# A fused four-layer kernel on one core: loads reordered, setup products in column tiles, separate slot tables for the first and last pair

**Profiler page.** The page is one execution under the profiler, slowest core; times in us unless marked ns, Lnnn a source line. Parts: engine busy times, 40 slices in busy tenths (PEclk is TensorE's granted clock), DMA queues, the critical chain, the costliest instruction groups (busy, mean ns, idle before and its releaser), DMA issues.

```text
span 1017.0 us, 18363 instructions
## 1 busy us (share of the span) xinstructions
PE 919.1 (90%) x5892; PEld 698.2 (69%) x5892; DVE 763.1 (75%) x2374; ACT 735.1 (72%) x1904; POOL 242.2 (24%) x239
## 2 busy tenths in 40 slices
PE   7887787999899989998999989998999899988986
PEld 5685655677677767776767767776767676766665
DVE  5276567888878987988888987888788887775432
ACT  1303466897879787987789787978798778977652
POOL 3022221232223140232223221413123222220100
PEclk9579888999999999999999999999999999999998
DMA  9701736282635545363637364554537272737300
GB/s 263 203 1 58 171 112 163 87 196 87 166 105 140 153 119 134 125 156 115 161 104 187 100 141 129 127 139 129 141 120 171 90 182 79 178 112 173 108 1 21
DMA packets 128313, 130.88 MB, mean 129 GB/s; under 512 B 16681, under 2 KB 121897, under 8 KB 125113
## 3 DMA queue, kind: packets, MB, share of 16 engines
q1 hardware_dynamic: 95834, 110.64, 41.6%
q10 hardware_dynamic: 32384, 19.08, 6.5%
HBM read 112.61 MB, written 17.07 MB: 128 GB/s over the span
## 4 chain that ended last, share of the span: by engine, by line
PE 55%; DVE 20%; ACT 16%; issue 7%; DMA 1%; POOL 1%; SPq 0%; DVEq 0%; ACTq 0%; POOLq 0%
PE ff_ps L1259 8%; PE PT_ps L1285 7%; PE ctx_ps L1306 5%; PE G L1065 5%; DVE bias L865 5%; ACT Pr L1008 4%; PE ff_ps L1240 4%; PE G L1140 3%; ACT L1008 3%; PE G L1073 3%; PE scores_ps L1268 3%; PE scores_ps L1271 3%; PE ff_ps L1226 3%; ACT PT L1021 2%; PE G L1136 2%
## 5 line engine op out<-in xcount | busy, mean ns | idle before, releaser
L1008 ACT ACTIVATE Pr<-bias,nmax 128x256 f32<-128x256 f32 x512 | 256.0, 503 | 148.0 <-DVE nmax L865 121.4
L865 DVE CUSTOM_DVE_ANT_0 bias<-scores_ps,bias 128x256 f32<-128x256 f32 x512 | 195.7, 419 | 74.1 <-issue 43.8
L1285 PE MATMUL PT_ps<-ident,Pr 128*128 128x128 f32 x1024 | 159.8, 279 | 11.0 <-ACT PT L1021 10.7
L1285 PEld LDWEIGHTS PT_ps<-ident,Pr 128*128 128x128 f32 x1024 | 117.1, 141 | 45.8 <-issue 29.7
L1021 ACT ACTIVATE PT<-PT_ps 128x512 f32<-128x512 f32 x256 | 148.3, 579 | 0.2 <-PE PT_ps L1285 0.2
L512 POOL TENSOR_TENSOR rstd<-var,half_neg 128x2 f32<-128x2 f32 (+1 forms) x64 | 40.3, 629 | 412.7 <-DVE var L637 245.1
L1240 PE MATMUL ff_ps<-ctxT,w 128*128 128x256 f32 x480 | 116.0, 385 | 7.9 <-ACT ffT L995 7.0
L1259 PE MATMUL ff_ps<-w,ffT 128*128 128x256 f32 x480 | 112.9, 384 | 0.0
L1268 PE MATMUL scores_ps<-mask_add,identb 128*128 128x512 bf16 x256 | 98.5, 385 | 4.7 <-issue 4.3
L1240 PEld LDWEIGHTS ff_ps<-ctxT,w 128*128 128x128 f32 x480 | 86.5, 190 | 21.2 <-ACT ffT L995 11.0
L1271 PE MATMUL scores_ps<-k_stack,q_stack 96*128 96x256 bf16 x512 | 99.5, 275 | 0.0
(11 more groups left out here) (212 smaller groups left out, 1745.9 us busy)
## 6 DMA issues: line engine op xcount, KB each, us to landing
bias<-in_fside_Bx16xSxS_dram SPq DMA_DIRECT2D x256, 256.0 KB, 3.1
part_dram<-front ACTq DMA_DIRECT2D x32, 384.0 KB, 3.0
q_stack<-part_dram SPq DMA_DIRECT2D x16, 384.0 KB, 4.5
k_stack<-part_dram SPq DMA_DIRECT2D x16, 384.0 KB, 7.8
F<-in_x_dram SPq DMA_DIRECT2D x16, 256.0 KB, 3.6
ada<-rows_dram SPq DMA_DIRECT2D x16, 256.0 KB, 5.4
q_stack<-part_dram SPq DMA_DIRECT2D x16, 256.0 KB, 5.3
k_stack<-part_dram SPq DMA_DIRECT2D x16, 256.0 KB, 8.5
```

Source lines behind the costliest of these rows:

```text
L865: nc.vector.tensor_tensor_reduce(out=t, in0=SP_[:, n % 2, q * S:(q + 1) * S], in1=t, scale=-1.0, scalar=BIG, op0=ALU.add, op1=ALU.min, acc ...
L1008: ins = nc.scalar.activation(Pr[:, n % PR, q, :], bias[:, n // CH % RING, 2 * (n % CH) + q, :], ACT.Exp, bias=nmax[:, n, q:q + 1], scale=-1.0,
L1285: ins = pe.transpose(TP[:, m % 2, c * S + q * P:c * S + (q + 1) * P], Pr[:, m % PR, q, c * P:(c + 1) * P], ident[:, :])
```

**Timings so far.**

- three timed runs, median: 1016.0 us (1015.59 to 1019.38)
- profiled execution: own time, span: 1018.89 us, 1017.0 us
- busy share of PE, DVE, ACT, POOL: 90%, 75%, 72%, 24%
- chain that ended last: PE 55%, DVE 20%, ACT 16%, issue 7%
- first head's score on PE: at 115.70 us
- granted clock, 0 to 20, 20 to 40, 40 to 60, 60 to 80, 80 to 100, 100 to 120 us: 1.00, 0.71, 0.50, 0.85, 1.00, 0.76
- granted clock, 160 to 500 and 500 to 900 us: 0.99, 1.00
- PE busy, 160 to 500 and 500 to 900 us: 315.00 of 340 us, 375.97 of 400 us
- PE busy, 980 to 1000 us: 14.09 of 20 us

**Task.**

```python
# L0: stencil on each 256x256 sequence
df = -gradv_Af + gradvv_Bf * 0.5
x = maximum(f + df * dt, 0.0)
# L1: adapter, expert chosen per sequence
hidden = gelu(x @ down_W.T + down_b)
hidden = where(valid, hidden @ expert_W[idx].T + expert_b[idx], hidden) + domain_emb[idx]
x = layer_norm(hidden @ up_W.T + up_b + x)
# L2: conditioned block; its small net
h = silu(noise_encoding(t) @ W1 + b1)
h = h @ W2 + b2
scale, shift = h @ Wsc + bsc, h @ Wsh + bsh
out = silu(scale * _layer_norm(x, gamma, beta) + shift) @ W_in + b_in
out = silu(scale * _layer_norm(out, gamma, beta) + shift) @ W_out + b_out
x = out + x
# L3: attention block; its small net
scale, shift = split(silu(sin_emb(timestep)) @ W_ada + b_ada)
x = ln(x) * (1.0 + scale) + shift
probs = softmax(where(src_mask, -inf, (q / 4) @ k.T + attention_bias))   # 16 heads of 16
x = x + (probs @ v) @ Wo + bo
h = ln(x) * g2 + beta2
return x + gelu2(h @ W1 + b1) @ W2 + b2
```

**Patch.**

- Loads are issued in another order and partly from ACT's queue, and the single semaphores over all grids and over all small-net weights become one per grid or per net.
- The products of the index matrix (`s_sel`), of the second layer of the small net (`s_h2`) and of the last one (`s_cond`) write four groups of 32 PSUM partitions, with 128 to 512 columns moving; `s_h2` and `s_cond` are then copied and transposed back.
- The clears of `etab` and of the padding move from POOL to DVE, and the halving of the grids from DVE to ACT.
- The slot table gets overriding tables for the first pair and for the last pair, and its own entries for the pairs between change too.
- `WARM` keeps two of its seven places.
- The last sequence's feed-forward has its own buffer (in `q_stack`), and its first step no longer waits for the last product of the sequence ahead.

```diff
-AT = {..., "x4": (26, 42), "ctx_spread": (15, 36), "inv5": (20, 42), "x5b": (22, 45),
-      "w2": ((31, 33, 34, 34), (47, 48, 48, 49)), "out": (35, 50), "store": (42, 51), "l0": (4, 17), ...}
+AT = {..., "x4": (21, 43), "ctx_spread": (16, 41), "inv5": (21, 43), "x5b": (38, 49),
+      "w2": ((31, 33, 33, 34), (47, 48, 49, 51)), "out": (35, 51), "store": (46, 52), "l0": (4, 17), ...}
+AT_FIRST = {"s_trig": (1, 1), "s_onehot": (2, 2), "s_grid": (1, 1), "s_h1": (1, 1), "s_h2": (5, 5), "s_h2t": (6, 6),
+            "s_sel": (2, 2), "s_cond": (10, 10), "s_condt": (11, 11), ..., "l0": (2, 18), "x1": (3, 21), ...}
+AT_LAST = {"ctx_spread": (15, 40), "ctx": (20, 36), ..., "hn": (23, 40), "hn_turn": (24, 50), "hT": (23, 41),
+           "x5b": (38, 70), "w1": ((25, 26, 28, 29), (50, 52, 52, 55)), ...,
+           "w2": ((31, 34, 44, 46), (60, 60, 61, 61)), "out": (79, 88), "store": (78, 89)}
-WARM = {"begin": 50, ("w_in", 0): 14, ("avg1", 0): 8, ("l0", 1): 10, ("x3_turn", 0): 14, ("q", 0): 8, "scores": 24}
+WARM = {"begin": 50, ("w_in", 0): 8}
...
+        end_ffT = qs[:, 0:H * S].bitcast(F32).rearrange("p (f n) -> p f n", f=FB)
...
+        def slot(step, j, b):
+            return (AT_FIRST if j == 0 and step in AT_FIRST else AT_LAST if j == PAIRS - 1 and step in AT_LAST else AT)[step][b]
...
-            for dst, src in ((gB2, grid("L0_cond_B_grid", 2)), (gA0, grid("L0_cond_A_grid", 0)),
-                             (gB1, grid("L0_cond_B_grid", 1)), (gA1, grid("L0_cond_A_grid", 1)),
-                             (gB0, grid("L0_cond_B_grid", 0))):
-                sp.dma_start(dst[:, :, :], src).then_inc(g_loaded, 16)
+            for dst, src, loaded in ((gA0, grid("L0_cond_A_grid", 0), gA0_in), (gB1, grid("L0_cond_B_grid", 1), gB1_in),
+                                     (gA1, grid("L0_cond_A_grid", 1), gA1_in), (gB2, grid("L0_cond_B_grid", 2), gB2_in),
+                                     (gB0, grid("L0_cond_B_grid", 0), gB0_in)):
+                sp.dma_start(dst[:, :, :], src).then_inc(loaded, 16)
...
-                    dve.wait_ge(g_loaded, 7 * 16)
...
+                    dve.wait_ge(halves, 3)
...
-                            pe.matmul(TP[0:B, c % 2, :], one_v[:, :], etab[:, c * 512:(c + 1) * 512],
-                                      start=True, stop=True).then_inc(sel_mm, 1)
...
+                        for t in range(4):
+                            ins = pe.matmul(TP[t * TILE:(t + 1) * TILE, k, :], one_v[:, :],
+                                            etab[:, (4 * k + t) * 512:(4 * k + t + 1) * 512], start=True, stop=True)
...
-                    for m in range(4):
-                        for c in range(4):
-                            ins = pe.matmul(FP[:, m * B:(m + 1) * B], cW2[:, c, m * P:(m + 1) * P], h1[:, c, :],
+                    for c in range(4):
+                        for m in range(4):
+                            ins = pe.matmul(FP[m * TILE:(m + 1) * TILE, 0:P], h1[:, c, :], cW2[:, c, m * P:(m + 1) * P],
                                             start=(c == 0), stop=(c == 3))
...
-                    if ends(j, b):
-                        act.wait_ge(w2_mm, 2 * j + b)
-                    elif m > 0:
+                    if m > 0 and not ends(j, b):
                         act.wait_ge(ff_ok, (2 * j + b) * STEPS + m)
```

More of the change, by code:

```diff
@@ L322, in bank, with ff_at @@
             return END_W1[m] if step == "w1" else {"ctx": GF[0], "wo": GF[1], "hn": SB[0]}[step]
+        def ff_at(j, b):
+            return end_ffT if ends(j, b) else ffT
         def tanh_at(j, b, m):
@@ L356, in run, with seqs, pieces @@
                 back(PAIRS - 1, n + SLOTS)
-        def seqs(step, n):
-            return [b for b in range(2) if AT[step][b] == n]
+        def slot(step, j, b):
+            return (AT_FIRST if j == 0 and step in AT_FIRST else AT_LAST if j == PAIRS - 1 and step in AT_LAST else AT)[step][b]
+        def seqs(step, j, n):
+            return [b for b in range(2) if slot(step, j, b) == n]
         def once(step, j, n):
-            return j == 0 and AT[step][0] == n
-        def pieces(step, n):
-            return [(b, m) for b in range(2) for m in range(len(AT[step][b])) if AT[step][b][m] == n]
+            return j == 0 and AT_FIRST[step][0] == n
+        def pieces(step, j, n):
+            return [(b, m) for b in range(2) for m in range(len(slot(step, j, b))) if slot(step, j, b)[m] == n]
         def later(j):
@@ L454, in _ @@
[L454 to L460, removed]
@@ L461, in _ @@
-            load_front(0, 1)
[L462 to L470, removed]
@@ new lines, in _ @@
+            for dst, src in ((cW2, mat("L2_cond_W2")), (cb2[:, :], i["L2_cond_b2"])):
+                sp.dma_start(dst, src).then_inc(c2_loaded, 16)
+            for dst, src in ((cWsc[:, :, :], mat("L2_cond_Wsc")), (cWsh, mat("L2_cond_Wsh")),
+                             (cWada[:, :, :], mat("L3_cond_W_ada")), (cb[:, 0:2], i["L2_cond_bsc"]),
+                             (cb[:, 2:4], i["L2_cond_bsh"]), (cb[:, 4:8], i["L3_cond_b_ada"])):
+                sp.dma_start(dst, src).then_inc(c3_loaded, 16)
@@ new lines, in _ @@
+            load_front(0, 1)
+            for dst, name in ((ln_g, "L1_cond_ln_gamma"), (ln_b, "L1_cond_ln_beta")):
+                sp.dma_start(dst[:, :], i[name].partition_broadcast(P)).then_inc(norm_loaded, 16)
+            for dst, name in ((gammaT, "gammaT"), (betaT, "betaT")):
+                sp.dma_start(dst[:, :, :], mat(name)).then_inc(norm_loaded, 16)
+            load_mask(0)
+            for dst, name in ((w_in, "L2_cond_W_in"), (w_out, "L2_cond_W_out")):
+                sp.dma_start(dst[:, :, :], mat(name)).then_inc(film_loaded, 16)
@@ L516, in inv @@
                     inv_std(var[:, b, 0:m], rstd[:, b, 0:m], var_ok[b], rstd_ok[b], 4 * j + k + 1)
-                for b in seqs("prods_p", n):
+                for b in seqs("prods_p", j, n):
                     pool.wait_ge(f_loaded[b], (j + 1) * 16)
@@ L528, in front @@
                     nc.gpsimd.tensor_copy(identb[:, :], ident[:, :]).then_inc(identb_ok, 1)
+                if once("s_mask", j, n):
                     next_mask(0, 0)
                     next_mask(0, 1)
-                for b in seqs("res1", n):
+                for b in seqs("res1", j, n):
                     if not later(j):
@@ L559, in back @@
             def back(j, n):
-                for b in seqs("ctx_spread", n):
+                for b in seqs("ctx_spread", j, n):
                     pool.wait_ge(ctx_ok, LEAD + GROUPS * j + GROUPS // 2 * (b + 1))
@@ L721, in front @@
                     link(ins)
-                for b in seqs("diffs", n):
+                for b in seqs("diffs", j, n):
                     nc.vector.tensor_tensor(X1[b][:, :, inner], p_b2[b][:, :, right], p_b2[b][:, :, left], ALU.subtract)
@@ L728, in front @@
                     nc.vector.tensor_tensor(X3[b][:, :, inner], X3[b][:, :, inner], p_b1[b][:, :, inner], ALU.subtract)
-                for b in seqs("edges", n):
+                for b in seqs("edges", j, n):
                     mine = slice(2 * b, 2 * b + 2)
@@ L741, in front @@
                     ins.then_inc(l0_in, 1)
-                for b in seqs("x1", n):
+                for b in seqs("x1", j, n):
                     mine = slice(2 * b, 2 * b + 2)
@@ L748, in front @@
                                                    in1=F[:, mine, :], op0=ALU.mult, op1=ALU.add).then_inc(x1_pre, 1)
-                for b in seqs("xs", n):
+                for b in seqs("xs", j, n):
                     mine = slice(2 * b, 2 * b + 2)
@@ L755, in front @@
                     row_stats(link, xs[b], stats[:, mine, :], mv[:, mine, :], var[:, b, :], var_ok[b])
-                for b in seqs("x2", n):
+                for b in seqs("x2", j, n):
                     mine = slice(2 * b, 2 * b + 2)
@@ L763, in front @@
                     nc.vector.tensor_tensor(x2[b], x2[b], bc(ln_b[:, :], 2), ALU.add).then_inc(x2_ok, 1)
-                for b in seqs("stat0", n):
+                for b in seqs("stat0", j, n):
                     dve.wait_ge(x2_ok, 2 * j + b + 1)
@@ L769, in front @@
                     if k == 1:
-                        for b in seqs("z", n):
+                        for b in seqs("z", j, n):
                             dve.wait_ge(win_mm, 2 * j + b + 1)
@@ L785, in front @@
                         affine(link, dst, GF[b] if k == 0 else dst, b)
-                for b in seqs("x3", n):
+                for b in seqs("x3", j, n):
                     mine = slice(2 * b, 2 * b + 2)
@@ L791, in front @@
                     row_stats(link, x3[b], stats[:, mine, :], mv[:, mine, :], var[:, b, :], var_ok[b])
-                for b in seqs("xn3", n):
+                for b in seqs("xn3", j, n):
                     mine = slice(2 * b, 2 * b + 2)
@@ L797, in front @@
                 for w in range(2):
-                    for b in seqs(("q_split", "k_split")[w], n):
```

(73 more changed lines are left out.)

259 lines of the change are left out of this document (137 added, 122 removed), and 27 rows, old and new, of tables (AT, AT_FIRST, AT_LAST).

**Forecast.** Until the first score at 115.70 us the kernel only prepares pair 0, each engine in slot order, so savings there move everything forward. Setup 20, end 6 and middle pairs 1 us less: 1016 - 20 - 6 - 1 = 989 us, range 974 to 1005.

**After the run.** The changed kernel takes 992.72 us (median of 4 runs, 990.43 to 994.1) against 1016.15 us before (4 runs). The profiled execution has a span of 992.3 us against 1017.0 us.

The account below looks back on a forecast made before the run.

Parts of the forecast that it names:

- The tiles take 11 us off the path of sequence 0: Setup: column tiles in index products, second and last small-net layers save 17 us, some 11 on sequence 0's path.
- The three sizes without tiles: Setup, before the change: index products hold PE 8.65 us, the small net's second layer 7.01 us, its last layer 10.07 us.
- the share of 11 in 17 us: Setup: of 17 us saved by tiles, some 11 lie on sequence 0's path, since DVE's normalisations run beside them.
- Earlier loads and the halving on ACT bring 4 us: Setup: first grid work waits until 12.7 us for a late small load; earlier loads and ACT halving bring 4 us.
- A higher clock gives 2 us more: Setup: a higher clock in the first stencil and adapter products gives 2 us more.
- The idle products that go are worth 3 us: Setup: removed idle products sum to some 16 us, mostly free as 5.52 us precede a later-ending wait; counted 3 us.
- Setup, "20 us less": Setup up to the first score: tiles, earlier loads, fewer idle products and higher clock together give 20 us less.
- End, 6 us less: Kernel end: sequence 0's feed-forward product (3.67 us) moves into PE's gaps, a filled gap gives 2 us more; 6 us less.
- Pairs between, 1 us less: Middle pairs: PE is busy 93% of the time and new slots move few steps; 1 us less.
- Slower, if the first heads run at half clock without idle products: First heads at half clock plus later waits in middle pairs eat the gain, ending at 1024 us; slower has chance 0.03.
- The 3 us for each of six middle pairs: Middle pairs, slower case: new slots put steps behind later waits, costing 3 us for each of six pairs.
- the first heads' share: First heads, slower case: without idle products they run at half clock and help eat the gain; no separate size given.

**Why the prediction came out as it did.**

The change took 24.3 us off 1016.15 us; 27 us had been forecast, and the range held the time. The main cause of the gain is the column tiles in the three products of the setup: put alone into the kernel before they took 13.7 us off the time (give or take 2.9), and undone in the changed kernel they cost 19.4 us (give or take 3.4). The second is the end of the kernel, 5.1 us. That the sum came so close is in part luck: the tiles brought more than forecast, the earlier loads less, the first pair's slots took away at the start what nobody had counted, and these errors are of both signs. What the parts cost when undone one at a time (19.4, 5.0, 4.6 and 3.8 us) adds up to 33 us, more than the whole change; the parts are not independent.

- **"The tiles take 11 us off the path of sequence 0": right in kind, somewhat small.** With the tiles alone the first score came 14.85 us earlier (115.70 to 100.85 us), of which up to 1.75 us are a small load that happened to land earlier. The index products fell from 8.65 to 1.92 us, and the first stencil product started 5.7 us earlier (29.53 to 23.86 us), the 1.75 us included. The second layer fell from 7.01 to 1.94 us, and the product of the means behind the last layer came 13.3 us earlier (60.40 to 47.10 us), since it now waits for DVE and not for PE. The three sizes without tiles were read rightly; the share of 11 in 17 us that would show on the path was the estimate that came out low. The Trainium skill, page "TensorEngine Tiling (Array Packing)", section "When to Use Tiling", names this form for an operand of at most 32 columns: swap the stationary and the moving operand and tile the columns four times. The trace agrees: the small nets' operands had 16 columns, and their second layer ran 3.6 times as fast (7.01 to 1.94 us).

- **"Earlier loads and the halving on ACT bring 4 us": this step failed, and a term was left out.** The stencil grids did land earlier: POOL's first product with them starts at 7.21 us instead of 12.84 us. But the first stencil product started 3.2 us later than with the tiles alone (27.07 against 23.86 us). DVE runs the small angles of the nets first and the 0/1 matrix only behind all eight large stencil operations, at 22.00 us instead of 19.45 us, and the index products wait for it. PE was idle for 4.32 us before them, and they ran at a clock of 0.50: 3.64 us, where the same products took 1.92 us in the old order. The loads are not to blame for that, the first pair's own slots are: with these alone put back to the common ones, and loads and halving as changed, the index products started at 18.89 us, took 1.92 us, and the first stencil product started at 22.59 us. So the slots cost 4.5 us at this place, for which the forecast had no term. The loads, the halving and the new order of the setup steps together bring 1.3 us there (23.86 to 22.59 us), or some 3 us by an estimate that takes out the small load's 1.75 us, not 4. No run changed the loads alone. DVE's order in the changed kernel, its timeline:

```profile
7.34 1.17 DVE L680 CAST t<-t3i 128x16 f32<-128x16 int32 x1
8.54 2.51 DVE L681 TENSOR_SCALAR x<-tb,fc 128x16 f32<-128x16 f32 x1
...
13.55 0.69 DVE L712 TENSOR_TENSOR gU<-PT 128x512 f32<-128x512 f32 x1
...
22.00 0.16 DVE L708 TENSOR_SCALAR x<-x 1x16 f32<-1x16 f32 x1
```

- **The same idle time explains a good part of why undoing the tiles cost more than adding them brought.** In the old order the tiles took the index products from 8.65 to 1.92 us, 6.7 us less; in the new order, where PE had been idle before them and the clock was 0.50, from 13.83 to 3.64 us, 10.2 us less. That is 3.5 us of the 5.7 us between 19.4 and 13.7 us, a difference that is itself uncertain by 4.5 us. The gain of a part of this change therefore depends on which other parts are there. The Trainium skill, page "TensorE: Matmul & The Clock Gate", section "Why this matters for your kernels", warns that idle gaps between bursts of products bring the lower clock back; the rows agree, with a gap of 4.21 us and a clock of 0.50 in the stretch behind it. A gap was not needed, though: in the kernel before the products followed without one and the clock fell to 0.50 by 26 us, under the last of them.

- **"A higher clock gives 2 us more": not seen.** The stretch from 22 to 36 us had a granted clock of 0.63 before and 0.62 after.

- **"The idle products that go are worth 3 us": about right, but not the ones that were named.** Put back, all of them cost 5.0 us (give or take 3.9) and moved the first head by 4.6 us. Those ahead of the scores had been taken for free because a wait followed them. They were not: back in the changed kernel they ran from 100.03 to 107.26 us and the score started right behind, while the stacks had landed by 103.7 us, so at least 3.0 us of the 4.6 us are theirs. Those in front of the turn of x3 and of q lengthened the way to the q product by 4.9 us, most of which was absorbed before the stacks were loaded. Those around the second stencil raised the clock from 0.74 to 0.91, and no gain of them is shown: the second gated product of layer 2 started at 66.85 us with them, and at 68.26 and 67.02 us in two executions without them. (The products that go took 17.4 us in the kernel before, for which the forecast had some 16.)

- **Setup, "20 us less": 15.1 us.** The tiles and the idle products brought more than forecast, the loads less, the clock nothing, and the first pair's own slots lost 4.5 us at the first stencil product. Those slots made up for it later: at the first head the kernel without them is 1.0 us behind, less than one program varies, and in time 3.8 us (give or take 3.7). With the tiles alone the second pair's first head began at 205.7 us, in the changed kernel at 208.1 us: the profiles show no gain of the rest of the setup's change on top of the tiles.

- **"End, 6 us less": right.** From the last head to the end it took 32.8 us instead of 37.9 us. With the last pair's own slots taken away it took 38.4 us again, and the time rose by 4.6 us (give or take 4.0). The mechanism is the one forecast: 16 products of sequence 0 (3.62 us) go into a wait of 3.67 us, and the hidden products behind the filled gap take 3.72 us, where they took 5.49 us before and 6.27 us with the slots taken away. The granted clock was 1.00 from 975 to 985 us in the changed kernel, and 0.50 from 995 to 1001 us in the kernel before, while they ran.

- **"Pairs between, 1 us less": nothing there.** From pair to pair it took 110.9 to 111.3 us before and 110.9 to 111.0 us after; the half-pairs only shift, 60.1 and 50.9 us instead of 58.9 and 52.1 us. The heads of the last pair are 4.0 us shorter (89.7 and 85.7 us), which the forecast did not have. About 1.8 us follow the common table, by the profiles of two kernels that differ in it alone (85.6 and 87.4 us). The rest is in the one profile of the kernel before, whose clock was 0.50 from 940 to 943 us. A kernel with the same program behind the setup took 87.1 us.

- **"Slower, if the first heads run at half clock without idle products": their clock was low, and it did not matter enough.** In the profile of the changed kernel the stretch from 110 to 120 us had a clock of 0.70, in that of the kernel with the last pair's slots undone 1.00, and these two are the same program up to the last pair. The 3 us for each of six middle pairs never came: the pairs took the same time. Of the 35 us between 989 and 1024 us these pairs were 18; for the other 17 us, the first heads' share, no sum was given, and between the two executions the second pair's first head differed by 4.6 us.

**What to carry to other kernels.**

Before counting an earlier load, follow the engine that consumes it to its next user: here the work on the grids began over 5 us earlier and the first stencil product came 4.5 us later than it could, because the new slots put the operand of PE's index products behind all of DVE's large stencil operations. Products with 16 columns per operand are worth tiling (and swapping, where they are the moving ones) even when the copies and transposes are added, and more so where the engine is at its lower clock. At the end of a kernel, look for independent work that can be moved from in front of the last chain into its waits, since it pays twice, by its own time and by the clock of what follows.

**What the runs showed of the hardware.**

Two of DVE's smallest operations lasted until POOL's operations beside them ended. A cast of 128x16 took 1.17 us and the next operation 2.51 us, where the kernel before needed 0.17 and 0.23 us for them with POOL idle. They ended at 8.51 and 11.05 us. They stand in DVE's order ahead of the 0/1 matrix for which PE waited. The timeline of POOL in the changed kernel:

```profile
7.21 1.26 POOL L554 TENSOR_TENSOR front<-F,gA 128x512 f32<-128x512 f32 x1 [5.36 <-DMA gB<-in_L_cond_B_grid_dram]
8.43 1.27 POOL L554 TENSOR_TENSOR front<-F,gB 128x512 f32<-128x512 f32 x1
9.64 1.38 POOL L557 MEMSET V<- 128x1536 f32 x1
```

POOL's operations end at 8.47, 9.70 and 11.02 us. The same is seen in the kernel before: the subtraction for `gU` took 1.64 us beside POOL's product before and 0.69 us after, when POOL was idle. The Trainium skill, page "SBUF — State Buffer", section "Summary: rules for kernel authors", says that where DVE is in its two-port mode, or has two SBUF inputs while the GpSimd operation reads SBUF, the second of the two to issue waits for the first. The subtraction, with two inputs beside a product that reads SBUF, agrees. The ends at 8.51 and 11.05 us would agree for operations with one input in the two-port mode; which mode they ran in no run here shows.

The same instructions on the same data can take 4.6 us less or more in the first 210 us, as two executions show. The changed kernel and the one with the last pair's slots undone are one program up to the last pair, and their second pair's first head begins at 208.1 and 203.5 us. In the view by stretches, first the changed kernel:

```profile
110.00:120.00 10.00, 7.55 (x27) 4.31 (x27) 5.96 (x23) 5.37 (x16) 0.70 (x1) 0.70 0.21 66
```

and then the other:

```profile
110.00:120.00 10.00, 7.38 (x55) 4.78 (x57) 8.39 (x33) 6.96 (x21) 3.17 (x3) 1.00 0.34 98
```

With PE busy for nearly the same time, the granted clock was 0.70 in one and 1.00 in the other, and DVE did 23 instead of 33 instructions. What decides between them was not tested. A single profile can't settle, by the start of a head, a part of this change that is worth under 5 us before the heads are in their rhythm.
